# A linear-attention and feed-forward block: the state's sum of a half split around the turning of z

## The edit

`sum_state` takes a range of key tiles. In each half that has one, its call behind feed_2's tile 0 becomes two: tiles 0 and 1 go behind the projection of key tile 3 and ahead of the wait for z, with a wait on k_sb of tile 1; tiles 2 and 3 stay behind feed_2's tile 0, with the wait on k_sb of tile 3. The wait for the kv of the sequence before stays with tile 0, the signal that the state is summed with tile 3. The products, their number and their order into the bank are the same. The two calls ahead of the first half stay whole.

```diff
-            def sum_state(h, kv_drained):
+            def sum_state(h, kv_drained, tiles=range(NT)):
 
-                if h.par == 0 and h.n >= 2:
+                if h.par == 0 and h.n >= 2 and 0 in tiles:
                     pe.wait_ge(kv_made, (h.n // 2) * 2 * EC + 2 * EC * h.lap)
                 pe.wait_ge(m_drained, kv_drained)
-                for t in range(NT):
+                for t in tiles:
                     for c in range(EC):
                         first = h.par == 0 and t == 0
                         last = h.par == 1 and t == NT - 1
                         mm = pe.matmul(state[:, c * AW:c * AW + P + 1], k_sb[:, t, c * P:c * P + P],
                                        v_sb[:, t, c, 0:P + 1], start=first and c == 0, stop=last,
                                        skip_group_check=True)
-                if h.par == 1:
+                if h.par == 1 and NT - 1 in tiles:
                     mm.then_inc(state_summed, 1)
...
                 if near:
                     project_kv(1, mu)
+                    first_keys_drained = mu.first + mu.k
                 pe.wait_ge(t_drained, attn_drained)
...
                     for t in range(2, NT):
                         project_kv(t, mu)
                     kv_drained = mu.first + mu.k
+                    sum_state(h.ahead(2), first_keys_drained, range(0, 2))
                 pe.wait_ge(z_made, h.at(NT, NT))
                 for c in range(EC):
                     turn(tu, [(t, z[:, t, c * P:c * P + P]) for t in range(NT)])
...
                 if near:
-                    sum_state(h.ahead(2), kv_drained)
+                    sum_state(h.ahead(2), kv_drained, range(2, NT))
                 pe.wait_ge(t_drained, h_turned)
```

## The computation

```python
# x: (8, 1024, 256), 16 heads of 16
q = elu(x @ Wq.T + bq) + 1
k = elu(x @ Wk.T + bk) + 1
v = x @ Wv.T + bv
KV = einsum('bhsd,bhsm->bhmd', k, v)                       # the state: a sum over all 1024 tokens
Z = 1.0 / (einsum('bhsd,bhd->bhs', q, k.sum(axis=2)) + 1e-6)
attn = einsum('bhsd,bhmd,bhs->bshm', q, KV, Z).reshape(8, 1024, 256)
x = layernorm(x + attn @ Wo.T + bo)
h = layer_norm(x, ln1_g, ln1_b)
h = gelu(h @ ternary(w1).T + b1)                           # 256 -> 1024
h = layer_norm(h, ln2_g, ln2_b)
out = layernorm(x + h @ ternary(w2).T + b2)                # 1024 -> 256
```

## The kernel as it stood

| | |
|---|---|
| time, median of 3 runs | 638.34 us (638.16 to 641.31) |
| profiled execution, its time | 637.35 us |
| profiled execution, span | 635.6 us |
| mean granted TensorE clock | 0.986 |
| PE busy | 596.8 us (94%) |
| DVE busy | 529.3 us (83%) |
| ACT busy | 384.0 us (60%) |
| POOL busy | 388.7 us (61%) |
| chain that ended last | PE 70%, DVE 18%, POOL 5%, issue 4%, ACT 2% |

### Profiler output for the unedited kernel

One profiled execution on the slowest core, in us unless ns is written; L12 is line 12 of the kernel. 1 busy time (PEld: TensorE's weight loads), 2 busy tenths in 40 slices (PEclk: granted clock), 3 DMA queues, 4 the chain that ended last, 5 costly groups with the idle time before them and its releaser, 6 DMA issues.

```text
span 635.6 us, 12091 instructions
## 1 busy us (share of the span) xinstructions
PE 596.8 (94%) x3878; PEld 525.2 (83%) x3878; DVE 529.3 (83%) x1335; ACT 384.0 (60%) x657; POOL 388.7 (61%) x557
## 2 busy tenths in 40 slices
PE   4996999999999999999999999999999999998795
PEld 3784688988888898888889888888889888886685
DVE  5766787879998789888898799887898798778786
ACT  6633847567584756757574775757477575604461
POOL 1405218369393857849395774939576592974873
PEclk9997999999999999999999999999999999999798
DMA  8401000010202020110202011020200101000002
GB/s 292 163 1 34 33 34 29 7 35 9 93 1 99 0 69 30 37 62 0 99 0 97 2 50 49 0 99 0 99 0 34 35 1 68 0 34 2 15 19 101
DMA packets 8385, 29.09 MB, mean 46 GB/s; under 512 B 1058, under 2 KB 1444, under 8 KB 8100
## 3 DMA queue, kind: packets, MB, share of 16 engines
q1 hardware_dynamic: 8208, 28.71, 12.9%
q10 hardware_dynamic: 148, 0.02, 0.0%
HBM read 20.33 MB, written 8.39 MB: 45 GB/s over the span
## 4 chain that ended last, share of the span: by engine, by line
PE 70%; DVE 18%; POOL 5%; issue 4%; ACT 2%; DMA 1%; DVEq 0%; ACTq 0%; SPq 0%; POOLq 0%
PE M L609 17%; PE F L591 15%; PE T L506 10%; PE F L518 7%; PE M L530 7%; PE state L543 4%; PE T L557 4%; PE T L569 4%; DVE y L1040 3%; DVE z L1061 3%; DVE st L1044 3%; DVE q_t L968 2%; DVE st L1021 1%; DVE g_lo L1095 1%; POOL mean_rows L405 1%
## 5 line engine op out<-in xcount | busy, mean ns | idle before, releaser
L1095 DVE SCALAR_TENSOR_TENSOR g_lo<-g,vec,g_hi 128x512 fp32r<-128x512 f32 x128 | 119.7, 937 | 31.4 <-ACT g_hi L835 30.9
L830 ACT ACTIVATE g<-F,b_all,step 128x512 f32<-128x512 f32 x128 | 99.6, 778 | 76.0 <-PE F L591 73.2
L609 PE MATMUL M<-w_t,g_hi 128*128 128x256 f32 x496 | 125.9, 291 | 1.9 <-DVE g_lo L1095 1.6
L609 PE MATMUL M<-w_t,g_lo 128*128 128x256 f32 x496 | 122.9, 283 | 0.0
L591 PE MATMUL F<-at_hi,w_t 128*128 128x512 f32 x256 | 107.1, 418 | 0.0
L434 POOL TENSOR_TENSOR r<-var,minus_half 128x4 f32<-128x4 f32 x16 | 17.5, 1091 | 143.8 <-DVE var L1053 143.8
L591 PE MATMUL F<-at_lo,w_t 128*128 128x512 f32 x256 | 101.2, 395 | 0.0
L609 PEld LDWEIGHTS M<-w_t,g_hi 128*128 128x128 f32 x496 | 94.4, 190 | 3.9 <-DVE g_lo L1095 2.0
L609 PEld LDWEIGHTS M<-w_t,g_lo 128*128 128x128 f32 x496 | 94.7, 191 | 1.2
L1021 DVE BATCH_NORM_STATS2 st<-T 128x6 f32<-128x512 f32 x128 | 87.4, 686 | 4.4 <-PE T L506 4.4
L835 ACT ACTIVATE g_hi<-g,vec 128x512 fp32r<-128x512 f32 x128 | 89.7, 713 | 0.0
(11 more groups left out here) (168 smaller groups left out, 1471.2 us busy)
## 6 DMA issues: line engine op xcount, KB each, us to landing
xt_raw<-in_x_turned SPq DMA_DIRECT2D x16, 512.0 KB, 3.7
x_bo<-in_x SPq DMA_DIRECT2D x16, 512.0 KB, 3.3
out<-y SPq DMA_DIRECT2D x15, 512.0 KB, 2.9
g<-in_w SPq DMA_DIRECT2D x2, 1024.0 KB, 8.8
attn<-in_wkv SPq DMA_DIRECT2D x1, 512.0 KB, 4.6
out<-y SPq DMA_DIRECT2D x2, 256.0 KB, 2.0
y<-in_wq SPq DMA_DIRECT2D x1, 256.0 KB, 2.8
y<-in_wo SPq DMA_DIRECT2D x1, 256.0 KB, 12.0
```

Of the source, the lines that this page charges most:

```text
L609: mm = pe.matmul(rows[:, 0:E], part[:, h.par, j, t * P:t * P + P], w2_t[:, j], start=(j == 0 and part is g_hi), stop=(j == HC - 1 and part ...
L830: act.activation(g[:, j], F[bank][:], ACT.Gelu, scale=step[:, 0:1], bias=b1_all[:, j:j + 1]).then_inc(gelu_made, 1)
L1095: dve.scalar_tensor_tensor(g_lo[:, h.par, j], g[:, j], vcol("g2", j), f32(g_hi[:, h.par, j]), ALU.mult, ALU.subtract).then_inc(g_lo_made, 1)
```

## A guess before measuring

TensorE was taken as the limit of a steady half except around z's turning. Gains of 9.0 us (twelve halves) and 1.8 us (two ahead), less 1.8 us for VectorE: 638.3 - 9.0 = 629.3 us, range 626.5 to 634.5.

## Measured

Faster: a run takes 1.7% less time than it did.

| | before | after |
|---|---|---|
| time, median | 639.01 us (638.16 to 641.31, 6 runs) | 628.31 us (626.84 to 629.02, 6 runs) |
| span of the profiled execution | 635.6 us | 626.9 us |
| PE busy | 596.8 us (94%) | 593.8 us (95%) |
| DVE busy | 529.3 us (83%) | 525.3 us (84%) |
| chain that ended last | PE 70%, DVE 18% | PE 80%, DVE 9% |

The ratio is 0.9827, 95% interval 0.9808 to 0.9847: 10.7 us less.

What follows compares the result with a forecast made beforehand.

Steps and rivals of the forecast that it cites:

- The gap's size: TensorE around the turning of z, steady half: 0.43 us waiting for z plus 0.32 us slower turns, about 0.75 us empty.
- the turning ends 0.16 us later: Turning of z on TensorE: predicted to come out some 0.14 us later, with 0.89 us of passes moved ahead.
- 1.8 us taken off for VectorE: VectorE from feed_1 to the next half: 1.8 us deducted for halves in which its 0.2 us margin runs out.
- The prediction's way to the other side: VectorE already paces odd halves, TensorE waits for attn instead; only 0.14 us delay in 14 halves stays: about 640 us (within 0.5%: 0.11).
- the two halves ahead of the steady ones: Two halves with a state sum ahead of the twelve: may give up to 0.89 us each, 1.8 us together.
- Twelve halves at 0.75 us: Twelve halves showing TensorE's wait for z: each gains 0.75 us, 9.0 us in all.
- the 10.8 us: Gain of the twelve halves (9.0 us) and the two ahead of them (1.8 us), before the deduction for VectorE.

## Afterwards

### Why the prediction was right, and where its sum was off

**The main cause.** In each steady half TensorE lost about 0.75 us around the turning of z, while VectorE made z, though almost everything else of the half is limited by TensorE. The change puts 0.89 us of products there that used to stand behind the turning. In the stretch from 85 to 525 us TensorE's idle time fell from 5.02 to 0.12 us, and a half from 36.74 to 35.93 us. It is the filling of that time that counts. With the same split but the first part just behind the turning, a half took 36.74 us and the kernel 636.6 us. With the first part left out altogether a half took 35.81 us, so these products cost 0.12 of their 0.89 us in their place (kernel 626.9 us against 628.3 us, which their ratios to the kernel before do not tell apart). With them 5 us ahead of the wait, behind project_o, the kernel took 628.9 us, as good.

**Not the length of the stretch behind z.** With one key tile taken from there and put ahead of project_o, from which VectorE's y1 and then z follow, the kernel took 639.9 us against 639.2 us for the kernel before beside it. The same tile put between project_o's chain and the wait for z gave 633.6 us against 638.4 us.

**The gap's size: 0.75 us predicted, and right for half of the halves.** The prediction added TensorE's idle time ahead of z (0.43 us) to what the eight turns took over an unbroken run (1.19 - 0.87 us). The sum is right; the second term is not one thing. TensorE's timeline before (start us, us, instruction, idle before and releaser):

```profile
313.62 0.28 PE L532 MATMUL M<-bk_parts,ones_r 128*128 128x256 f32 x1
314.33 1.19 PE L506 MATMUL T<-ident,z 128*128 128x128 f32 x8 [0.42 <-DVE z L1061]
315.27 0.37 PE L609 MATMUL M<-w_t,g_hi 128*128 128x256 f32 x1
```

and after:

```profile
309.01 0.28 PE L532 MATMUL M<-bk_parts,ones_r 128*128 128x256 f32 x1
309.13 1.05 PE L543 MATMUL state<-v_sb,k_sb 128*128 128x129 f32 x8
310.02 1.04 PE L506 MATMUL T<-ident,z 128*128 128x128 f32 x8
310.81 0.36 PE L609 MATMUL M<-w_t,g_hi 128*128 128x256 f32 x1
```

TensorE's records overlap: L532 is 0.28 us long, but where nothing is waited for, the next product starts 0.12 us behind its start. So the turning could have started at 313.74 us and lost 0.59 us to z, not the 0.42 us that the row counts from the end of L532. Inside the turning, feed_2 starts 0.94 us behind the first turn, and 0.79 us after the change: 0.15 us more, at the stop for z and at a second stop for a PSUM bank. Together 0.74 us. With only 0.45 us of work in the gap both stops were still there.

From the start of key tile 2's projection to the end of the turning the trace shows 4.62 us before and 4.78 us after: the turning ends 0.16 us later, 0.14 was predicted. With 0.89 us less behind it, a half gains 0.73 us, and the halves of odd number did (36.67 to 35.93 us); those of even number gained more (36.80 to 35.93 us).

**The step that failed: 1.8 us taken off for VectorE.** The prediction held that VectorE, nearly full from feed_1 to the next half, waits 0.98 us for ScalarE's g_hi, that this wait would shrink to about 0.2 us, and that the 0.2 us would run out in some halves and take back 1.8 us in all. The wait shrank as predicted, and did not run out. The same g_lo of an odd half after the change:

```profile
320.04 0.94 DVE L1097 SCALAR_TENSOR_TENSOR g_lo<-g,vec,g_hi 128x512 fp32r<-128x512 f32 x1 [0.20 <-ACT g_hi L837]
```

So VectorE took nothing back. The prediction's way to the other side, that VectorE already paced the odd halves, had the wrong halves: in the kernel before it was an even half in which the last gelu turn waited for a bank that VectorE frees with its gelu statistics,

```profile
368.42 0.42 PEld L506 LDWEIGHTS T<-ident,g 128*128 128x128 f32 x4 [0.36 <-DVE st L1021]
```

and after the change neither half has that wait. So the even halves gained 0.87 us, 0.13 more than the odd ones. VectorE's timeline in such a half before:

```profile
359.22 1.04 DVE L1095 SCALAR_TENSOR_TENSOR g_lo<-g,vec,g_hi 128x512 fp32r<-128x512 f32 x1 [0.44 <-ACT g_hi L835]
362.06 1.31 DVE L1095 SCALAR_TENSOR_TENSOR g_lo<-g,vec,g_hi 128x512 fp32r<-128x512 f32 x1 [1.80 <-ACT g_hi L835]
```

and GpSimd's beside it:

```profile
362.10 4.72 POOL L378 TENSOR_TENSOR x_bo<-x_bo,bo_all 128x256 f32<-128x256 f32 x4
```

After the change the second of these g_lo reads, with GpSimd beside it:

```profile
355.97 0.87 DVE L1097 SCALAR_TENSOR_TENSOR g_lo<-g,vec,g_hi 128x512 fp32r<-128x512 f32 x1 [1.74 <-ACT g_hi L837]
355.54 1.91 POOL L409 TENSOR_TENSOR x_e<-x_e,mean_rows 128x256 f32<-128x256 f32 x2
```

It starts 10.0 us behind the start of the turning, 11.1 us before, since ScalarE's g_hi comes with TensorE's feed_1, and it takes 0.87 us, not 1.31. The bank is free 15.9 us behind the start of the turning, 17.4 us before: 1.5 us earlier, more than the 1.05 us by which TensorE comes to that turn earlier. Why this g_lo is shorter stays open: GpSimd adds 128x256 tiles beside it both times.

That VectorE took nothing back holds for this order only. With one key tile in the gap, the same g_lo of the odd halves took 1.32 us (0.87 us in the kernel before), the bank came free no earlier than in the kernel before (16.9 us behind the start of the turning), and those halves gained 0.10 us of 0.44. A term for VectorE was not without reason; its size here was nothing.

**The ends.** For the two halves ahead of the steady ones 1.8 us were predicted. The trace has them 1.35 us shorter, once the 1.13 us are set aside by which half 0 started later in the profiled execution: a load of x turned landed late there, in a part of the program that the change does not touch. In the last half with a state sum nothing is gained behind the turning: what ended last there runs from z by VectorE's at_lo and the second layer norm to GpSimd, and is not waiting for feed_1. In the trace z is 8.9 us early at that point, feed_1 10.0 us, and the end 8.7 us. With the late start set aside the trace's gain is 9.8 us (1.35 at the start, 8.67 in the eleven steady halves behind it, 0.2 lost at the end), at the edge of what the ratio allows (9.8 to 12.3 us).

**The sum.** Twelve halves at 0.75 us and 1.8 us at the start, less 1.8 us for VectorE, made 9.0 us; 10.7 us were measured. The gap and its filling were read rightly. What VectorE took back was nothing, not 1.8 us. That the 10.8 us without it nearly meet the 10.7 us is in part luck: the 0.13 us more in every other half, which was not foreseen, makes up for a start and an end that gave less than predicted.

### What to carry to other kernels

Where the engine that limits a kernel waits once in each round for a result of another, move into that wait work whose operands are long ready and which now stands behind it; price it as the smaller of the work and the empty time, and count in the empty time also what the instructions behind the wait take over an unbroken run. The place need not be next to the wait, but it must be off the chain that leads to the awaited result: the same 0.45 us a half gave 4.8 us of time behind that chain's fork and nothing ahead of it. Look in the trace at the engine that has to follow: a piece moved halfway (one key tile) cost it its margin, most of all in every other half, where the whole move (two) did not. And a moved piece may wait only for what it itself needs; one wait for a tile too many cost some 9 us here (1.0147 of the time before against 1.0006).

### What the runs showed of the hardware

Eight turns of z through TensorE took 1.19 us where there was a wait ahead of them and 0.87 us where there was none. That looks like a slow restart, and is mostly not one. From the first turn's start to that of the next product it is 0.94 us against 0.79 us; the rest is that TensorE's records overlap (0.28 us long, 0.12 us from start to start), so that the first record behind a stop counts in full. Of the 0.15 us, 0.04 us are a stop in mid-group for a PSUM bank, whose release (statistics ended at 314.81 us) the fifth turn's load follows at 314.86 us, and some 0.05 us go behind each of the two stops, where the second turn starts 0.16 or 0.17 us behind the first and not 0.11 us.

The same 128x512 g_lo of VectorE took between 0.73 and 1.33 us. In the kernel before, 24 of its 128 records have no 128x256 instruction of GpSimd beside them, and take 0.73 to 0.75 us; 61 have GpSimd's additions or products of two 128x256 tiles beside them for most of their time, and take 0.74 to 1.33 us, 1.04 us in the median. By the Trainium skill, "SBUF — State Buffer", section "Who interferes with whom", "A DVE instruction with two SBUF inputs contends with a GpSimd instruction that reads SBUF"; g_lo reads g and g_hi from SBUF, and the trace's 0.73 us against 1.04 us agree, though no run here took GpSimd's work away.
